# Two buffers for the experts' gelu values, and routing gates from the tanh of half a difference

## The chip, the cores and the metric

The kernel runs on all 8 cores of one Trainium2 chip. The metric is the device time in microseconds (us) of the slowest core, as the median of the runs. PE is TensorE, ACT is ScalarE, DVE is VectorE, POOL is GpSimd, SP is the queue that issues the large DMAs.

## The reference

Two blocks are added to x (2 sequences, 1024 tokens, 256 features). Cut to what matters here:

```python
x = x + _L0_ffn_ref(_L0_cond_ref(cond, x, ...), gate_w, w1, b1, w2, b2)   # a GRU over the sequence, then 14 experts
x = x + _L1_ffn_ref(_L1_cond_ref(x, cond, weight), w_gate, w_up, w_down)  # a conditioned mix, then a quantized FFN

# _L0_ffn_ref, E = 14 experts of 256 -> 512 -> 256
logits = x @ gate_w.T
probs = softmax(logits)
top2_p, top2_i = top_k(probs, 2)
w = top2_p / maximum(top2_p.sum(-1), 1e-10)
hh = gelu(einsum('nd,edf->nef', x, w1) + b1)          # the exact gelu
all_out = einsum('nef,efd->ned', hh, w2) + b2
result = clip(x + w[:, 0:1] * all_out[n, top2_i[:, 0]] + w[:, 1:2] * all_out[n, top2_i[:, 1]], -100, 100)
```

Every expert is computed for every token; the two gates of a token that are not zero pick two of the 14 results. Of the softmax, after the division by the sum of the two highest, only the difference of the two highest logits is left: the second highest has the share 1 / (1 + exp(best - second)), which is 0.5 + 0.5 tanh((second - best) / 2), and the highest has the rest.

## The kernel before, in words

A core owns 256 tokens (TOK, in NT = 2 tiles of 128) and computes everything for them. The program has three stages. The GRU is solved in a loop of passes that ends at about 108 us; its last part gives hT, the tokens' states transposed, as two fp16 parts (hT_hi, hT_lo) and in fp32 (hT_all). The 14 experts follow, up to about 195 us, and then the mix and the quantized FFN, up to about 216 us.

**Splitting.** A product of fp32 numbers is made of three fp16 products. Weights of an expert lie in `raw(e)` (one of 8 slots, loaded by SP). `high(e, which)` on ACT writes the high part of w1 (which = 0) or w2 (which = 1) into `w_split_sb`, `low(e, which)` on DVE the remainder (L1454 to L1458). There are two halves of `w_split_sb`, for even and odd e.

**One expert, by engine.** PE: `up(e, half)` (L610 to L622) makes two of the four column groups of hidden values in PSUM, 12 matmuls for each half; `down(e)` (L624 to L642) makes 16 matmuls with the high part `hid_hi` (L635), waits for `hid_made` (e + 1) and makes 8 with the low part `hid_lo` (L640). ACT: `hidden(e)` (L940 to L953) for each half makes two gelus from PSUM into `hid` (fp32), and copies them to `hid_hi` (fp16). DVE: `hidden_low(e)` (L1449 to L1453) makes `hid_lo` = `hid` - `hid_hi` and signals `hid_made`; `accumulate(e)` (L1516 to L1522) adds gate times the result in PSUM to `acc`, in one instruction for each token tile.

**What orders it.** Every engine runs its list in the order in which it is written, and all waits are on semaphores. PE starts with up(0) and up(1), then for each e: down(e), up(e + 2). Ahead of the first expert ACT loads the exp table (L956), takes the exp of the logits' distance to the highest (L958), loads the gelu table (L959), and goes on with `hidden(0)`, `high(2, 0)`, `hidden(1)`, `high(3, 0)`. In `hidden(e)` there is one fp32 buffer `hid`, so the gelus of e wait until DVE has made `hid_lo` of e - 1:

```python
act.wait_ge(s["up_made"], 2 * e + half + 1)
if e:
    act.wait_ge(s["hid_made"], e)
```

DVE's list between the loop and the second expert is: `low_after(1)`, the logits' three instructions (L1462 to L1464), `low_after(3)` (both L1305), `hidden_low(0)`, four instructions on the exponentials (L1468 to L1471), `low(2, 0)` (L1457), 16 small instructions that choose the two experts and make the gates (L1473 to L1488), one for `gate_dn` (L1492), `hidden_low(1)`, `low(3, 0)`. `chained` gives each small instruction a semaphore and waits for it ahead of the next.

**The base.** The gates are transposed on PE after down(1) (`turn_gates`, L660), copied by ACT after `hidden(2)` (L975), and `base()` (L666, L668) between the two halves of up(3) makes gates times b2, plus the tokens' states, in PSUM. DVE copies it into `acc` (L1537) and then adds the results of experts 0 and 1. down(2) waits for `acc_made` of expert 0, since it writes the same bank.

POOL waits for `gate_made` and then makes the mix weights (L327, L328). SP waits for `hid_made` 2 before it loads the weights of experts 8 and 9. In the rounds e = 2 to 7 DVE also makes one sum of magnitudes (`magnitudes`, L1496) for the later quantization.

Of the kernel before, what the change touches and what calls it, by code (L numbers as in the profile page):

```python
# [5 lines left out]
P = 128  # L6
# [3 lines left out]
KF = FF // P  # L10
# [67 lines left out]
def build(nc, a):  # L78
    ctx = ExitStack()
    with ctx:  # L80
# [97 lines left out]
        hid = cut(room, 2064, KF * TOK).rearrange("p (f t) -> p f t", f=KF)  # L178
# [12 lines left out]
        lg, dl, ex, pr, pr2, eq, cd, sel1, sel, gate, gate_dn = (by_expert(i) for i in range(11))  # L191
        st = cut(room, 8310, 8 * NT).rearrange("p (i n) -> p i n", i=8)
# [33 lines left out]
        def p_dn(e, t):  # L226
# [15 lines left out]
            "loop_done", "late_low", "hi_made", "lo_made", "gelu_made", "hid32_made", "logits_made", "gchain", "ex_asked", "ex_made",  # L242
# [60 lines left out]
        def _(pool):  # L303
# [21 lines left out]
            pool.wait_ge(s["gate_made"], 1)  # L325
# [15 lines left out]
        def _(pe):  # L341
# [302 lines left out]
            def last_down():  # L644
# [6 lines left out]
                for t in range(NT):  # L651
                    for f in range(KF):
                        last = mm(p_dn(e, t), hid[:, f, t * P:(t + 1) * P], w2[:, f], start=(f == 0), stop=(f == KF - 1),
                                  skip_group_check=True)
# [82 lines left out]
        def _(act):  # L737
# [202 lines left out]
            def hidden(e):  # L940
                for half in range(2):
                    act.wait_ge(s["up_made"], 2 * e + half + 1)
                    if e:
                        act.wait_ge(s["hid_made"], e)
                    if e > 1:
                        act.wait_ge(s["dn_made"], NT * (e - 1))
                    for f in (2 * half, 2 * half + 1):
                        A(hid[:, f], p_up[e % 2][half][:, f % 2 * TOK:(f % 2 + 1) * TOK], ACT.Gelu, bias=b1_sb[:, e, f:f + 1],  # L948
# [4 lines left out]
                    A(hid_hi[:, e % 2, 2 * half:2 * half + 2], hid[:, 2 * half:2 * half + 2], ACT.Copy).then_inc(s["hid32_made"], 1)  # L953
# [65 lines left out]
        def _(dve):  # L1019
# [421 lines left out]
            def chained(inst):  # L1441

                inst.then_inc(s["gchain"], 1)
                count[0] += 1
                dve.wait_ge(s["gchain"], count[0])

            row = lambda i: st[:, i].unsqueeze(2).broadcast_to([P, NT, NE])
            order = desc[:].unsqueeze(1).broadcast_to([P, NT, NE])
            def hidden_low(e):  # L1449
# [3 lines left out]
                V.tensor_tensor(hid_lo[:, e % 2], hid, hid_hi[:, e % 2], ALU.subtract).then_inc(s["hid_made"], 1)  # L1453
# [15 lines left out]
            chained(V.reciprocal(st[:, 2], st[:, 1]))  # L1469
            chained(V.tensor_tensor(pr[:], ex[:], row(2), ALU.mult))  # L1470
            chained(V.tensor_reduce(st[:, 3], pr[:], X, ALU.max))  # L1471
            low(2, 0)
            chained(V.tensor_tensor(eq[:], pr[:], row(3), ALU.is_equal))  # L1473
            chained(V.tensor_tensor(cd[:], eq[:], order, ALU.mult))
            chained(V.tensor_reduce(st[:, 4], cd[:], X, ALU.max))
            chained(V.tensor_tensor(sel1[:], order, row(4), ALU.is_equal))
            chained(V.scalar_tensor_tensor(out=pr2[:], in0=sel1[:], scalar=-2.0, in1=pr[:], op0=ALU.mult, op1=ALU.add))
            chained(V.tensor_reduce(st[:, 5], pr2[:], X, ALU.max))
            chained(V.tensor_tensor(eq[:], pr2[:], row(5), ALU.is_equal))
            chained(V.tensor_tensor(cd[:], eq[:], order, ALU.mult))  # L1480
            chained(V.tensor_reduce(st[:, 6], cd[:], X, ALU.max))
            chained(V.tensor_tensor(sel[:], order, row(6), ALU.is_equal))
            chained(V.tensor_tensor(sel[:], sel[:], sel1[:], ALU.add))
            chained(V.tensor_tensor(st[:, 7], st[:, 3], st[:, 5], ALU.add))
            chained(V.tensor_scalar(st[:, 7], st[:, 7], 1e-10, None, ALU.max))
            chained(V.reciprocal(st[:, 7], st[:, 7]))
            chained(V.tensor_tensor(gate[:], pr[:], sel[:], ALU.mult))
            V.tensor_tensor(gate[:], gate[:], row(7), ALU.mult).then_inc(s["gate_made"], 1)  # L1488
            dve.wait_ge(s["gate_made"], 1)


            chained(V.tensor_scalar(gate_dn[:], gate[:], 1.0 / W_SCALE, None, ALU.mult))  # L1492
# [185 lines left out]
```

## Time and profile before

| | us |
|---|---|
| time, median of 3 runs | 220.74 (220.19, 220.74, 221.34) |
| profiled execution, its own time | 219.23 |
| span of its slowest core (core 2) | 217.7 |
| spans of the 8 cores | 213.8 to 217.7 |
| PE busy | 175.6 (81%) |
| DVE busy | 171.1 (79%) |
| ACT busy | 153.9 (71%) |

The span runs from the first to the last instruction of a core; the profiled execution's own time is 1.5 us more than the longest of them, and the median of the runs 1.5 us more than that. Times in the rows are microseconds from the start of a core's span. PE's busy time is that of its matmuls, which overlap a little, so the distance from the start of one group to the start of the next is the better measure of what it costs.

### The profile page before, as it was taken

What the parts mean: (1) busy time and instruction counts of PE and PEld (TensorE: products, weight loads), DVE (VectorE), ACT (ScalarE), POOL (GpSimd) and SP (SyncE); (2) the same over time, 40 slices, a digit from 0 to 9 for tenths busy, and PEclk for the clock granted to TensorE, in tenths of its full rate; (3) what the DMA queues carried; (4) which work ended last, traced back from release to release, by engine and by line L of the source; (5) the groups of instructions that cost most, each with busy time, mean ns of one, the idle gap of its engine ahead of it and who ended that gap; (6) DMA issues with size and microseconds to landing.
All of it is one profiled execution on the core that took longest, in us unless ns stands there. A gap on an engine that the chain in (4) does not pass through costs nothing.

```text
span 217.7 us, 4428 instructions; the slowest of 8 cores (213.8 to 217.7 us)
## 1 busy us (share of the span) xinstructions
PE 175.6 (81%) x1345; PEld 137.5 (63%) x1345; DVE 171.1 (79%) x322; ACT 153.9 (71%) x289; POOL 9.4 (4%) x24
## 2 busy tenths in 40 slices
PE   0256987996998599675998869999999999994844
PEld 0236774665876388332786747888888888872322
DVE  0352988999878899999854659799999999865493
ACT  2034897886687887858778465899888799955561
POOL 5000000000000000000000070021000000000000
PEclk9999999999999999999699996999999999999788
DMA  4999994000195000000039329545400000000001
GB/s 115 255 312 323 284 309 178 0 3 2 39 316 226 0 5 2 0 3 0 0 104 324 157 84 345 176 175 205 179 5 0 0 3 0 3 0 2 2 0 48
DMA packets 4802, 22.75 MB, mean 104 GB/s; under 512 B 926, under 2 KB 1324, under 8 KB 2604
## 3 DMA queue, kind: packets, MB, share of 16 engines
q1 hardware_dynamic: 4636, 22.47, 31.4%
q8 instruction: 11, 0.18, 0.3%
q14 instruction: 11, 0.09, 0.2%
q10 hardware_dynamic: 144, 0.01, 0.0%
HBM read 22.21 MB, written 0.26 MB: 103 GB/s over the span
## 4 chain that ended last, share of the span: by engine, by line
PE 52%; DVE 17%; issue 12%; ACT 11%; DMA 3%; DVEq 1%; PEld 0%; ACTq 0%; PEldq 0%
PE bank L350 15%; PE bank L620 14%; PE bank L635 9%; PE bank L640 5%; ACT room L813 4%; DMA small<-in_small 3%; PE bank L345 2%; PE bank L446 2%; DVE room L1242 1%; DVE room L1272 1%; PE bank L432 1%; PE bank L716 1%; DVE room L1582 1%; ACT room L770 1%; ACT pre_room L780 1%
## 5 line engine op out<-in xcount | busy, mean ns | idle before, releaser
L350 PE MATMUL bank<-parts 128*128 128x256 f16 x216 | 31.2, 301 | 5.3 <-ACT parts L754 2.6
L620 PE MATMUL bank<-hT_hi,w_split_sb 128*128 128x256 f16 x224 | 34.5, 278 | 1.0 <-DVE w_split_sb L1457 1.0
L813 ACT ACTIVATE room<-bank,vb_act 128x256 f32<-128x256 f32 x64 | 25.8, 479 | 8.8 <-PE bank L350 8.5
L948 ACT ACTIVATE room<-bank,b_sb 128x256 f32<-128x256 f32 x56 | 23.2, 465 | 11.1 <-PE bank L620 6.1
L350 PEld LDWEIGHTS bank<-parts 128*128 128x128 f16 x216 | 22.7, 108 | 10.2 <-issue 5.7
L635 PE MATMUL bank<-w_split_sb,room 128*128 128x256 f16 x208 | 24.9, 273 | 0.9 <-ACT room L953 0.9
L620 PEld LDWEIGHTS bank<-hT_hi,w_split_sb 128*128 128x128 f16 x224 | 22.2, 100 | 4.3 <-issue 1.5
L635 PEld LDWEIGHTS bank<-w_split_sb,room 128*128 128x128 f16 x208 | 20.1, 98 | 4.2 <-issue 1.8
L1453 DVE TENSOR_TENSOR room<-room 128x1024 f16<-128x1024 f32 x13 | 15.9, 1224 | 8.7 <-ACT room L953 8.5
L620 PE MATMUL bank<-hT_lo,w_split_sb 128*128 128x256 f16 x112 | 21.9, 278 | 0.0
L1457 DVE SCALAR_TENSOR_TENSOR w_split_sb<-main,w_split_sb 128x1024 f16<-128x1024 f32 x16 | 19.1, 1217 | 0.2 <-DVE room L1471 0.2
L953 ACT ACTIVATE room<-room 128x512 f16<-128x512 f32 x26 | 16.4, 630 | 2.4
L350 PE MATMUL bank<-state,parts 128*128 128x256 f16 x128 | 17.9, 272 | 0.0
L938 ACT ACTIVATE w_split_sb<-main 128x1024 f16<-128x1024 f32 x16 | 16.3, 1040 | 0.0
L1117 DVE TENSOR_TENSOR_SCAN state<-rough_room 128x515 f16<-128x515 f16 x12 | 14.7, 1227 | 0.4 <-issue 0.3
L640 PE MATMUL bank<-w_split_sb,room 128*128 128x256 f16 x104 | 13.5, 273 | 1.5 <-DVE room L1453 1.5
L350 PEld LDWEIGHTS bank<-state,parts 128*128 128x128 f16 x128 | 12.4, 97 | 3.2
L1521 DVE SCALAR_TENSOR_TENSOR room<-bank,room 128x256 f32<-128x256 f32 x28 | 12.2, 475 | 2.3 <-PE bank L640 2.1
L350 PE MATMUL bank<-pre_room,parts 128*128 128x256 f16 x80 | 11.5, 271 | 3.0 <-DVE pre_room L1232 2.4
L620 PEld LDWEIGHTS bank<-hT_lo,w_split_sb 128*128 128x128 f16 x112 | 11.2, 100 | 1.5
L640 PEld LDWEIGHTS bank<-w_split_sb,room 128*128 128x128 f16 x104 | 10.1, 98 | 2.9 <-issue 1.7
L350 PEld LDWEIGHTS bank<-pre_room,parts 128*128 128x128 f16 x80 | 7.3, 96 | 6.7 <-issue 5.1
(200 smaller groups left out, 303.8 us busy)
## 6 DMA issues: line engine op xcount, KB each, us to landing
main<-in_w SPq DMA_DIRECT2D x10, 1024.0 KB, 12.6
head<-in_w SPq DMA_DIRECT2D x4, 1024.0 KB, 8.4
head<-in_first SPq DMA_DIRECT2D x6, 512.0 KB, 10.4
pre_room<-in_wgT SPq DMA_DIRECT2D x1, 1024.0 KB, 6.9
pre_room<-in_wuT SPq DMA_DIRECT2D x1, 1024.0 KB, 10.9
pre_room<-in_wdT SPq DMA_DIRECT2D x1, 1024.0 KB, 12.8
head<-in_first SPq DMA_DIRECT2D x1, 256.0 KB, 12.4
x_res<-in_x_res SPq DMA_DIRECT2D x1, 256.0 KB
```

The source lines that it names most:

```text
L350: last = mm(half_of(bank, m), weights[:, gt, k, m * P:(m + 1) * P], values[:, k], start=(first and k + m == 0), stop=True, skip_group_chec ...
L620: last = mm(p_up[e % 2][half][:, f % 2 * TOK:(f % 2 + 1) * TOK], w1_part(e, part)[:, k, f * P:(f + 1) * P], states[:, k], start=(i + k == ...
L635: mm(p_dn(e, t), hid_hi[:, e % 2, f, t * P:(t + 1) * P], w2_part(e, part)[:, f], start=(t + part + f == 0), stop=False, skip_group_check=True)
L640: last = mm(p_dn(e, t), hid_lo[:, e % 2, f, t * P:(t + 1) * P], w2_part(e, 0)[:, f], start=False, stop=(f == KF - 1), skip_group_check=True)
L813: last = A(values[:, SCANS[f"{p}{b}"] % 4, m], half_of(held(gt, b), m), func, bias=bias[:, gt * KD + m:gt * KD + m + 1], scale=scale)
L938: A(w_part(e, which, 0), w_raw(e, which), ACT.Copy, scale=W_SCALE).then_inc(s["hi_made"], 1)
L948: A(hid[:, f], p_up[e % 2][half][:, f % 2 * TOK:(f % 2 + 1) * TOK], ACT.Gelu, bias=b1_sb[:, e, f:f + 1], scale=1.0 / PRE_SCALE).then_inc(s ...
L953: A(hid_hi[:, e % 2, 2 * half:2 * half + 2], hid[:, 2 * half:2 * half + 2], ACT.Copy).then_inc(s["hid32_made"], 1)
L1117: V.tensor_tensor_scan(flat(state16[:, n % NBL])[:, 0:SPAN], flat(keep16[:, n % 3])[:, 0:SPAN], flat(taken16[:, n % 2])[:, 0:SPAN], 0.0, A ...
L1453: V.tensor_tensor(hid_lo[:, e % 2], hid, hid_hi[:, e % 2], ALU.subtract).then_inc(s["hid_made"], 1)
L1457: V.scalar_tensor_tensor(out=w_part(e, which, 1), in0=w_raw(e, which), scalar=W_SCALE, in1=w_part(e, which, 0), op0=ALU.mult, op1=ALU.subt ...
L1521: V.scalar_tensor_tensor(out=acc[:, t], in0=p_dn(e, t), scalar=(gate_dn if e < NE - 1 else gate)[:, t, e:e + 1], in1=acc[:, t], op0=ALU.mu ...
```

## The change

The gelus' values get a second buffer (room at column 0, free once the loop is over), so `hidden(e)` no longer waits for `hid_made`. The exp, its table load and the softmax go. DVE finds the best and the second logit from the logits themselves (ties go to the lower expert, by `order`, as before), ACT takes one Tanh on 128x2 numbers after `hidden(0)`, and DVE makes the two shares and the gates from it. Experts 0 and 1 are accumulated when they are ready, and the base is added to `acc` after them; expert 2 waits for that.

```diff
-        hid = cut(room, 2064, KF * TOK).rearrange("p (f t) -> p f t", f=KF)
+        hid = [cut(room, at, KF * TOK).rearrange("p (f t) -> p f t", f=KF) for at in (2064, 0)]
...
@@ POOL, and turn_gates on PE
-            pool.wait_ge(s["gate_made"], 1)
+            pool.wait_ge(s["gate_made"], NT)
...
-                pe.wait_ge(s["gate_made"], 1)
+                pe.wait_ge(s["gate_made"], NT)
...
@@ hidden(e) on ACT
                     act.wait_ge(s["up_made"], 2 * e + half + 1)
-                    if e:
-                        act.wait_ge(s["hid_made"], e)
                     if e > 1:
                         act.wait_ge(s["dn_made"], NT * (e - 1))
...
-            nc.scalar.preload_act_table_set("exp_and_others")
-            act.wait_ge(s["ex_asked"], 1)
-            A(ex[:], dl[:], ACT.Exp).then_inc(s["ex_made"], 1)
             nc.scalar.preload_act_table_set("gelu_and_others")
             act.wait_ge(s["ld_small"], 16 * 7)
             hidden(0)
+            act.wait_ge(s["behind_made"], 1)
+            A(lean[:], behind[:], ACT.Tanh, scale=0.5 / H_SCALE).then_inc(s["lean_made"], 1)
             high(*LATER[0])
             hidden(1)
             high(*LATER[1])
...
@@ DVE ahead of the experts
+            def after(*steps):
+                for step in steps:
+                    step.then_inc(s["gchain"], 1)
+                    count[0] += 1
+                dve.wait_ge(s["gchain"], count[0])
+
+            def placed(out, values, top):
+
+                for t in range(NT):
+                    yield V.scalar_tensor_tensor(out=out[:, t], in0=values[:, t], scalar=top[:, t:t + 1], in1=desc[:], op0=ALU.is_equal, op1=ALU.mult)
+
             low_after(1).then_inc(s["late_low"], 1)
             dve.wait_ge(s["logits_made"], 1)
-            chained(V.tensor_scalar(lg[:].rearrange("p n e -> p (n e)"), p_logits[:, 0:NT * NE], 1.0 / H_SCALE, None, ALU.mult))
-            chained(V.tensor_reduce(st[:, 0], lg[:], X, ALU.max))
-            V.tensor_tensor(dl[:], lg[:], row(0), ALU.subtract).then_inc(s["ex_asked"], 1)
+            logits_ = p_logits[:, 0:NT * NE].rearrange("p (n e) -> p n e", n=NT)
+            after(V.tensor_reduce(best[:], logits_, X, ALU.max), V.tensor_copy(lg[:], logits_))
+            after(*placed(place, lg, best))
+            after(V.tensor_reduce(at_best[:], place[:], X, ALU.max))
+            after(V.tensor_tensor(chosen[:], order, by_token(at_best), ALU.is_equal))
+            after(V.scalar_tensor_tensor(out=others[:], in0=chosen[:], scalar=-3e38, in1=lg[:], op0=ALU.mult, op1=ALU.add))
+            after(V.tensor_reduce(second[:], others[:], X, ALU.max))
+            V.tensor_tensor(behind[:], second[:], best[:], ALU.subtract).then_inc(s["behind_made"], 1)
+            after(*placed(place_2, others, second))
             low_after(3).then_inc(s["late_low"], 1)
+            after(V.tensor_reduce(at_second[:], place_2[:], X, ALU.max))
+            after(V.tensor_tensor(chosen_2[:], order, by_token(at_second), ALU.is_equal))
             hidden_low(0)
-            dve.wait_ge(s["ex_made"], 1)
-            chained(V.tensor_reduce(st[:, 1], ex[:], X, ALU.add))
...
             low(2, 0)
-            chained(V.tensor_tensor(eq[:], pr[:], row(3), ALU.is_equal))
...
-            V.tensor_tensor(gate[:], gate[:], row(7), ALU.mult).then_inc(s["gate_made"], 1)
...
+            dve.wait_ge(s["lean_made"], 1)
+            after(V.tensor_scalar(best_share[:], lean[:], -0.5, 0.5, ALU.mult, ALU.add),
+                  V.tensor_scalar(second_share[:], lean[:], 0.5, 0.5, ALU.mult, ALU.add))
+            after(V.tensor_tensor(gate_1[:], chosen[:], by_token(best_share), ALU.mult))
+            for t in range(NT):
+                V.scalar_tensor_tensor(out=gate[:, t], in0=chosen_2[:, t], scalar=second_share[:, t:t + 1], in1=gate_1[:, t],
+                                       op0=ALU.mult, op1=ALU.add).then_inc(s["gate_made"], 1)
+            dve.wait_ge(s["gate_made"], NT)
+            after(V.tensor_scalar(gate_dn[:], gate[:], 1.0 / W_SCALE, None, ALU.mult))
...
@@ accumulate(e) on DVE
-                    if e:
-                        dve.wait_ge(s["acc_made"], NT * (e - 1) + t + 1)
+                    if e == 0:
+                        V.tensor_scalar(acc[:, t], p_dn(e, t), gate_dn[:, t, e:e + 1], None, ALU.mult).then_inc(s["acc_made"], 1)
+                        continue
+                    dve.wait_ge(s["acc_made"], NT * (e - 1) + t + 1)
+                    if e == 2:
+                        dve.wait_ge(s["base_taken"], 1)
...
+            accumulate(0)
             for e in range(1, NE):
...
+                accumulate(e)
                 if e == 1:
                     dve.wait_ge(s["base_made"], 1)
-                    V.tensor_copy(acc.rearrange("p n d -> p (n d)"), p_base[:, 0:NT * D]).then_inc(s["base_taken"], 1)
-                    dve.wait_ge(s["base_taken"], 1)
-                    accumulate(0)
-                accumulate(e)
+                    dve.wait_ge(s["acc_made"], 2 * NT)
+                    both = acc.rearrange("p n d -> p (n d)")
+                    V.tensor_tensor(both, p_base[:, 0:NT * D], both, ALU.add).then_inc(s["base_taken"], 1)
```

## Rows read from the trace of the kernel before

**Rows 1.** The page's first part: busy us (share of span), instructions.

```profile
PE 175.6 (81%) x1345; PEld 137.5 (63%) x1345; DVE 171.1 (79%) x322; ACT 153.9 (71%) x289; POOL 9.4 (4%) x24
```

**Rows 2.** Core 2, the chain that ended last: start us, us, what.

```profile
120.62 0.20 DVE room L1474
```

**Rows 3.** Core 2, timeline of PE: start us, us, work, [idle before it <- releaser].

```profile
110.65 0.60 PE L620 MATMUL bank<-hT_hi,w_split_sb 128*128 128x256 f16 x4
...
116.90 1.91 PE L635 MATMUL bank<-w_split_sb,room 128*128 128x256 f16 x16 [0.85 <-ACT room L953]
...
120.67 0.60 PE L620 MATMUL bank<-hT_hi,w_split_sb 128*128 128x256 f16 x4 [0.99 <-DVE w_split_sb L1457]
...
126.67 1.03 PE L640 MATMUL bank<-w_split_sb,room 128*128 128x256 f16 x8 [1.47 <-DVE room L1453]
...
127.92 0.60 PE L620 MATMUL bank<-hT_hi,w_split_sb 128*128 128x256 f16 x4
...
132.83 1.06 PE L620 MATMUL bank<-hT_hi,w_split_sb 128*128 128x256 f16 x4
...
135.39 2.00 PE L635 MATMUL bank<-w_split_sb,room 128*128 128x256 f16 x16
```

**Rows 4.** Core 2, timeline of PE, one expert in the steady part: up(4), down(3), up(5).

```profile
138.09 0.60 PE L620 MATMUL bank<-hT_hi,w_split_sb 128*128 128x256 f16 x4
...
140.71 1.91 PE L635 MATMUL bank<-w_split_sb,room 128*128 128x256 f16 x16
...
142.46 1.04 PE L640 MATMUL bank<-w_split_sb,room 128*128 128x256 f16 x8
...
143.33 0.60 PE L620 MATMUL bank<-hT_hi,w_split_sb 128*128 128x256 f16 x4
```

**Rows 5.** Core 0, timeline of PE: the base's first instruction and the next after it.

```profile
129.86 0.67 PE L666 MATMUL bank<-b_sb,room 14*128 14x256 f32 x2 [0.70 <-ACT room L975]
...
132.27 0.60 PE L620 MATMUL bank<-hT_hi,w_split_sb 128*128 128x256 f16 x4
```

**Rows 6.** Core 2, timeline of ACT: the loop's end to the fourth expert's gelus.

```profile
109.46 1.28 ACT L956 ACT_TABLE_LOAD   x1
...
113.74 0.84 ACT L948 ACTIVATE room<-bank,b_sb 128x256 f32<-128x256 f32 x2
...
116.66 1.04 ACT L938 ACTIVATE w_split_sb<-main 128x1024 f16<-128x1024 f32 x1
...
118.18 0.84 ACT L948 ACTIVATE room<-bank,b_sb 128x256 f32<-128x256 f32 x2 [0.48 <-DVE room L1453]
...
126.68 0.84 ACT L948 ACTIVATE room<-bank,b_sb 128x256 f32<-128x256 f32 x2 [4.54 <-DVE room L1453]
...
139.78 0.84 ACT L948 ACTIVATE room<-bank,b_sb 128x256 f32<-128x256 f32 x2 [0.52 <-PE bank L620]
```

**Rows 7.** Core 2, timeline of DVE: the loop's end to the accumulation of experts 0, 1.

```profile
111.34 0.18 DVE L1462 TENSOR_SCALAR room<-bank 128x28 f32<-128x28 f32 x1
...
116.86 1.23 DVE L1453 TENSOR_TENSOR room<-room 128x1024 f16<-128x1024 f32 x1 [3.62 <-ACT room L953]
...
119.19 1.23 DVE L1457 SCALAR_TENSOR_TENSOR w_split_sb<-main,w_split_sb 128x1024 f16<-128x1024 f32 x1 [0.17 <-DVE room L1471]
...
125.27 1.26 DVE L1453 TENSOR_TENSOR room<-room 128x1024 f16<-128x1024 f32 x1 [0.17 <-DVE room L1492]
...
134.15 1.66 DVE L1521 SCALAR_TENSOR_TENSOR room<-bank,room 128x256 f32<-128x256 f32 x4 [0.18 <-DVE room L1537]
```

**Rows 8.** Core 5, timeline of PE: its first up matmul and its down(2).

```profile
111.74 0.60 PE L620 MATMUL bank<-hT_hi,w_split_sb 128*128 128x256 f16 x4
...
135.84 1.91 PE L635 MATMUL bank<-w_split_sb,room 128*128 128x256 f16 x16 [1.19 <-DVE room L1521]
```

**Rows 9.** Span and mean granted clock of one core.

```profile
core 5: 217.3 us, clock 0.957
```

**Rows 10.** Core 2, busy us by stretch: PE, PEld, DVE, ACT, POOL; PEclk; DMA share; GB/s.

```profile
132.00:134.00 2.00, 2.00 (x11) 1.63 (x11) 1.96 (x3) 1.19 (x3) 0.00 (x0) 0.54 1.08 430
```

More of the change, by code:

```diff
@@ L190, in build @@
         by_expert = lambda i: cut(room, 8000 + i * NT * NE, NT * NE).rearrange("p (n e) -> p n e", n=NT)
-        lg, dl, ex, pr, pr2, eq, cd, sel1, sel, gate, gate_dn = (by_expert(i) for i in range(11))
-        st = cut(room, 8310, 8 * NT).rearrange("p (i n) -> p i n", i=8)
+        lg, others, place, place_2, chosen, chosen_2, gate_1, gate, gate_dn = (by_expert(i) for i in range(9))
+        best, second, at_best, at_second, behind, lean, best_share, second_share = (cut(room, 8310 + NT * i, NT) for i in range(8))
         wabs = cut(room, 8370, 6).rearrange("p (h i) -> p h i", h=2)
@@ L241, in build @@
             "moved_s", "worst_s", "flag_summed", "far_made", "limit_pe", "limit_act", "limit_dve",
-            "loop_done", "late_low", "hi_made", "lo_made", "gelu_made", "hid32_made", "logits_made", "gchain", "ex_asked", "ex_made",
+            "loop_done", "late_low", "hi_made", "lo_made", "gelu_made", "hid32_made", "logits_made", "gchain", "behind_made", "lean_made",
             "gate_made", "gateT_made", "gateT_copied", "base_made", "base_taken", "up_made", "hid_made", "dn_made", "acc_made", "clip_made", "x1_made",
@@ L652, in last_down @@
                     for f in range(KF):
-                        last = mm(p_dn(e, t), hid[:, f, t * P:(t + 1) * P], w2[:, f], start=(f == 0), stop=(f == KF - 1),
+                        last = mm(p_dn(e, t), hid[e % 2][:, f, t * P:(t + 1) * P], w2[:, f], start=(f == 0), stop=(f == KF - 1),
                                   skip_group_check=True)
@@ L947, in hidden @@
                     for f in (2 * half, 2 * half + 1):
-                        A(hid[:, f], p_up[e % 2][half][:, f % 2 * TOK:(f % 2 + 1) * TOK], ACT.Gelu, bias=b1_sb[:, e, f:f + 1],
+                        A(hid[e % 2][:, f], p_up[e % 2][half][:, f % 2 * TOK:(f % 2 + 1) * TOK], ACT.Gelu, bias=b1_sb[:, e, f:f + 1],
                           scale=1.0 / PRE_SCALE).then_inc(s["gelu_made"], 1)
@@ L952, in hidden @@
                     act.wait_ge(s["gelu_made"], KF * e + 2 * half + 2)
-                    A(hid_hi[:, e % 2, 2 * half:2 * half + 2], hid[:, 2 * half:2 * half + 2], ACT.Copy).then_inc(s["hid32_made"], 1)
-            nc.scalar.preload_act_table_set("exp_and_others")
-            act.wait_ge(s["ex_asked"], 1)
-            A(ex[:], dl[:], ACT.Exp).then_inc(s["ex_made"], 1)
+                    A(hid_hi[:, e % 2, 2 * half:2 * half + 2], hid[e % 2][:, 2 * half:2 * half + 2], ACT.Copy).then_inc(s["hid32_made"], 1)
             nc.scalar.preload_act_table_set("gelu_and_others")
@@ L1439, in _ @@
             count = [0]
[L1441 to L1447, printed above, removed]
+            by_token = lambda v: v[:].unsqueeze(2).broadcast_to([P, NT, NE])
             order = desc[:].unsqueeze(1).broadcast_to([P, NT, NE])
@@ L1452, in hidden_low @@
                     dve.wait_ge(s["dn_made"], NT * (e - 1))
-                V.tensor_tensor(hid_lo[:, e % 2], hid, hid_hi[:, e % 2], ALU.subtract).then_inc(s["hid_made"], 1)
+                V.tensor_tensor(hid_lo[:, e % 2], hid[e % 2], hid_hi[:, e % 2], ALU.subtract).then_inc(s["hid_made"], 1)
             def low(e, which):
@@ L1471, in _ @@
-            chained(V.tensor_reduce(st[:, 3], pr[:], X, ALU.max))
-            low(2, 0)
-            chained(V.tensor_tensor(eq[:], pr[:], row(3), ALU.is_equal))
[L1474 to L1485, printed above, removed]
@@ L1486, in _ @@
-            chained(V.reciprocal(st[:, 7], st[:, 7]))
-            chained(V.tensor_tensor(gate[:], pr[:], sel[:], ALU.mult))
-            V.tensor_tensor(gate[:], gate[:], row(7), ALU.mult).then_inc(s["gate_made"], 1)
-            dve.wait_ge(s["gate_made"], 1)
-            chained(V.tensor_scalar(gate_dn[:], gate[:], 1.0 / W_SCALE, None, ALU.mult))
+            low(2, 0)
+            dve.wait_ge(s["lean_made"], 1)
+            after(V.tensor_scalar(best_share[:], lean[:], -0.5, 0.5, ALU.mult, ALU.add),
+                  V.tensor_scalar(second_share[:], lean[:], 0.5, 0.5, ALU.mult, ALU.add))
```

2 lines of the change are left out of this document (removed).

## The prediction

> **What bounds the kernel now.** I began with the page's busy times [rows 1]: PE 81%, DVE 79%, ACT 71%. No engine is full, so the shares decide nothing; the reader should go to the stretch that the change touches, from the loop's end (about 110 us) to down(2) at 135.39. The chain of waits is the next view. In this stretch it runs through the small gate instructions on DVE, of which one stands here [rows 2], and not through PE. The timelines say where PE stood still. On core 2 PE starts its first up matmul at 110.65 and down(2) at 135.39, and on the way shows idles of 0.85 us (for the copy of expert 0's gelus), 0.99 (for `low(2, 0)`) and 1.47 (for `hidden_low(1)`) [rows 3], then 0.70 for the copied gates and 1.19 for `accumulate(0)`, seen best on cores 0 and 5 [rows 5, 8]. ACT shows the cause of the largest: the gelus of expert 2 start at 126.68 after 4.54 us of idleness released by `hidden_low(1)` [rows 6], and that stands at 125.27 behind the 16 small instructions [rows 7]. From down(3) on things differ: up, down high and down low follow without a gap, 138.09 to 143.33, 5.24 us for an expert [rows 4]. There PE bounds, and whatever the transition gives, the rest hands on unchanged.
>
> **What PE must do.** From [rows 4]: two halves of up take 140.71 - 138.09 = 2.62, so one 1.31; the high matmuls of down 1.75, the low ones 0.87. Down's low part and the gates' transposes together take 127.92 - 126.67 = 1.25 [rows 3], so the transposes 0.38. The base takes 132.27 - 129.86 = 2.41 at full clock [rows 5]. Without any wait, from the first up matmul to down(2): 4 halves 5.24, down(0) 2.62, up(2) 2.62, down(1) 2.62, transposes 0.38, half of up(3) 1.31, base 2.41, other half 1.31: **18.51 us**. Before it took 135.39 - 110.65 = 24.74 on core 2. So at most 6.23 us can go there. The question is which wait remains. I put the changed lists on core 2's times.
>
> **ACT.** Removed: the exp, one of two table loads of 1.28 [rows 6], and the wait for `hid_made`. The load left over ends at 109.46 + 1.28 = 110.74, before there is anything to read. Gelus start 139.78 - 138.09 = 1.69 after their half of up starts [rows 4, 6], so at 112.34, where they stood at 113.74. `hidden(e)` takes 116.66 - 113.74 = 2.92: `hid_hi` of expert 0 is whole at about 115.3, ahead of PE, which comes to down(0) at 115.89. The Tanh is new; it is on 128x2 numbers, and I bound it by 0.1 below and by a 128x256 gelu, 0.42 (half of 0.84 for two), above; I take 0.2, as it is nearer to nothing. `high(2, 0)` then ends at 115.3 + 0.2 + 1.04 = 116.5, `hidden(1)` at 119.5 (its first gelu waited for DVE until 118.18 and no longer does), `high(3, 0)` at 120.5. Expert 2's gelus can start at 118.51 + 1.69 = 120.5, six microseconds earlier. ACT then waits about a microsecond for the transposes, which PE makes at 123.75; the copy is there at about 124.6, and PE wants it after half of up(3), at 125.44. Slack 0.8.
>
> **DVE.** A chained small instruction costs 0.29: 16 of them lie between 120.62 [rows 2] and 125.27 [rows 7], 4.65 in all. The trace has no chained STT of 128x14 with a scalar of its own and no small reduce from PSUM; below I bound each by 0.18, the busy time of L1462, above by 0.45, half more than the step. I take 0.29, since what a step costs is mostly the wait, not the elements, and the second of a pair adds 0.18. From 111.34, where the logits' first instruction starts: three pairs 1.41, four singles 1.16, `behind` 0.1, in all 2.67, up to 114.0. `low_after(3)`, formerly earlier, is now behind them; at 1.23, like its twin at 119.19 [rows 7], up to 115.2. Only down(1) needs it. Two singles, 115.8. `hidden_low(0)` ends at 117.05, where PE wants it at 115.89 + 1.75 = 117.64: slack 0.6. `low(2, 0)` ends at 118.3, and up(2) is due at 118.51: slack 0.2, the tightest of all. Then two pairs and two singles, 1.5, and the gates are there at 119.8, where before they were only just ahead of 125.27; `hidden_low(1)` ends at 121.0, for down(1)'s low part due at 122.88, and `low(3, 0)` at 122.3, for up(3) due at 124.13. All the small instructions are then under PE's work.
>
> **The rest.** `accumulate(0)` moves ahead of the base: four such instructions took 1.66 [rows 7], so two 0.8, done at 123.1 where down(2) wants it at 129.16. A copy and two of the four go from behind the base; one 128x512 addition comes. Costing between nothing and twice those four, it delays only expert 2's accumulation, five microseconds later, so I cost it at nothing; the cover is down(2) and up(4). POOL starts earlier by the same 5 us; its products are read in round 4. SP's loads of experts 8 and 9, behind `hid_made` 2, go out at 121 instead of 126.6, while the last three large loads end; nobody reads them for 25 us. Nothing of it is late.
>
> **The sum.** Core 2: 6.23 us less. Core 5 leaves the loop later, at 111.74, with down(2) at 135.84 [rows 8]; there 18.51 give 130.25, so 5.59 less, and 217.3 [rows 9] becomes 211.7, while core 2 comes to 211.5. Cores whose PE is early against DVE are held a little by `low(2, 0)`, and they are not the last ones. The slowest span goes from 217.7 to 211.7, 6.0 less. Profiled execution: 219.23 - 6.0 = 213.2. The median of the runs is 1.5 above the profiled execution, and I take the same distance: 220.74 - 6.0 = **214.7**.
>
> **A rule against the trace.** One exp-to-gelu switch cost 1.28 us: the gelus start at 113.74, as the second load ends. The Trainium skill, ScalarE: Activation LUTs, section What ACT_TABLE_LOAD costs, states about 2.66 us for a switch, a drain included; here no such drain shows. By it the remaining load would end at 112.1, still before 112.34, and the sum would stay. It matters for the second rival.
>
> **Rivals.**
> 1. *DVE's new forms are dear.* At 0.45 for each of 9 steps ahead of `low(2, 0)`, it ends 1.4 later, and up(2) is late by 1.2 on core 2. Core 5 has some 0.6 more slack: its first up matmul is 1.09 later than core 2's, its down(2), which DVE sets, only 0.45 [rows 3, 8]. Then about 1 us of the gain is lost: 215.7. For: slack of only 0.2. Against: the chain's steps all measure 0.29 though they differ in kind. 8%.
> 2. *The change doesn't do what it says: the Tanh brings two loads back*, one to its set and one back to gelu's. By the rows 2 x 1.28 = 2.56 ahead of `high(2, 0)`: it ends at 119.1, `low(2, 0)` at 120.4, and up(2) starts 2.0 late; all later terms have that much slack or keep it: 216.7. For: the trace shows Tanh only in the GRU, with another table. Against: the diff loads one. 3%. The Trainium skill, same page, section Table sets, names tanh with the exp and the sigmoid sets, and by its 2.66 for each the rival would give 219.4; it also says that a function missing from the set runs at full speed, which would cost nothing.
> 3. *The late stage draws badly.* Runs of the same kernel differ by 1.15 us, and which core ends last changes. If the gain falls on cores that aren't last, only 5 us are seen: 215.8. 7%.
> 4. *Slower: the half clock.* Before, core 2 was granted 0.54 from 132 to 134 [rows 10], half of up(3) and the start of the next taking 135.39 - 132.83 = 2.56 instead of 1.31 [rows 3]. That followed a stretch in which PE had stood still repeatedly. If the denser stretch should instead bring the lower level (1.2 of 2.4 GHz) on in the experts' steady part and hold it, every microsecond of PE's work costs one more; from 7.1 us of work on it is slower than before by over 0.5%, and 10 us of work make 214.7 + 10 = 224.7. For: the clock does move in this kernel. Against: it was granted wholly where PE had no gaps. 2%.
>
> **How the numbers follow.** The forecast itself, no wait of PE but slivers, has 80%; its own range is 213.7 to 215.7, from a gain of 5.6 (core 5 alone counts) to 6.2 and half a microsecond of run spread on either side, rounded outward. To hold 8 in 10 with the bounds of DVE's steps and rivals 1 to 3, the range is 213.4 to 216.7. What a measurement of this kernel can tell from no change is about 0.5%, 1.1 us. Forecast and rivals 1 to 3 are all faster by more: 0.97. Within 0.5%: 0.01, for a mixture of rivals. Slower: 0.02.
>
> **What would show it.** In the changed profile on a core like core 2: gelus of expert 0 at 112.3, a single table load ahead of the experts, DVE's small instructions split by `low_after(3)`, `hidden_low(1)` at about 119.8, down(2) 18.5 to 19 us after the first up matmul, and 5.24 for an expert after that. Wrong would be: an idle of PE over 0.5 us ahead of up(2) (rival 1), loads around the Tanh (2), a down(2) that is early and an end that isn't (something after it takes the gain), or a PEclk near 0.5 between 110 and 190 (4).

## The result, and the profile after

| | before | after |
|---|---|---|
| time, median (runs) | 220.81 us (4) | 214.06 us (4; 213.5 to 214.3) |
| ratio | | 0.9692, 95% interval 0.9660 to 0.9724 |
| profiled execution, its own time | 219.23 us | 214.05 us |
| span of the slowest core | 217.7 us (core 2) | 212.5 us (core 5) |
| mean span of the 8 cores | 216.3 us | 210.4 us |

The kernel is 6.75 us faster; 214.7 was forecast, with 6.0 of gain. Below, times are medians of the fast runs; four of the kernels had one run in a slower state, which is left out. The page of the changed kernel shows as little as the one of before did [rows 1]: PE's share rises by one point, since it does the same in less time. The clock row of the slices has no dip in the experts.

```profile
PE 173.2 (82%) x1345; PEld 136.3 (64%) x1345; DVE 170.1 (80%) x317; ACT 152.4 (72%) x288; POOL 9.4 (4%) x24
...
PEclk9999999999999999999999999999999999998875
```

The timeline of PE on core 2 is the one to put beside [rows 3]. It starts 0.66 earlier in the span than before, so 0.66 is to be taken from every date of the prediction. From the first up matmul, 109.99, to down(2), 128.45, are **18.46 us**, and no row between them shows an idle; before it was 24.74.

```profile
109.99 0.60 PE L620 MATMUL bank<-hT_hi,w_split_sb 128*128 128x256 f16 x4
...
115.22 1.91 PE L635 MATMUL bank<-w_split_sb,room 128*128 128x256 f16 x16
...
117.84 0.60 PE L620 MATMUL bank<-hT_hi,w_split_sb 128*128 128x256 f16 x4
...
120.46 1.91 PE L635 MATMUL bank<-w_split_sb,room 128*128 128x256 f16 x16
...
128.45 1.91 PE L635 MATMUL bank<-w_split_sb,room 128*128 128x256 f16 x16
```

ACT, beside [rows 6]: one load; the first gelus wait 1.54 us for PE, not for a table; the Tanh takes 0.19; the gelus of expert 1 follow `high(2, 0)` at once, and those of expert 2 start at 119.47 instead of 126.68.

```profile
108.74 1.28 ACT L954 ACT_TABLE_LOAD   x1
...
111.56 0.84 ACT L946 ACTIVATE room<-bank,b_sb 128x256 f32<-128x256 f32 x2 [1.54 <-PE bank L620]
...
114.48 0.19 ACT L958 ACTIVATE room<-room 128x2 f32<-128x2 f32 x1
...
115.52 0.82 ACT L946 ACTIVATE room<-bank,b_sb 128x256 f32<-128x256 f32 x2
...
119.47 0.84 ACT L946 ACTIVATE room<-bank,b_sb 128x256 f32<-128x256 f32 x2
```

DVE, beside [rows 7]: the first logits' instruction, `low_after(3)`, `hidden_low(0)`, `low(2, 0)` and `hidden_low(1)`, the last now at 118.94, where it stood at 125.27.

```profile
110.61 0.18 DVE L1465 TENSOR_REDUCE room<-bank 128x2 f32<-128x28 f32 x1
...
113.40 1.23 DVE L1302 SCALAR_TENSOR_TENSOR w_split_sb<-main,w_split_sb 128x1024 f16<-128x1024 f32 x1
...
115.18 1.23 DVE L1444 TENSOR_TENSOR room<-room 128x1024 f16<-128x1024 f32 x1 [0.17 <-DVE room L1475]
...
116.33 1.22 DVE L1448 SCALAR_TENSOR_TENSOR w_split_sb<-main,w_split_sb 128x1024 f16<-128x1024 f32 x1
...
118.94 1.26 DVE L1444 TENSOR_TENSOR room<-room 128x1024 f16<-128x1024 f32 x1 [0.17 <-DVE room L1486]
```

Core 5, now the slowest, is not like core 2. Its PE starts up only 0.41 us after the table load began (core 2: 1.25), so DVE is late against it. The low part of down(0) waits 0.26 for `hidden_low(0)`, and up(2) a further 0.21. Groups of matmuls overlap by 0.16 to 0.17 (down's high part is busy for 1.91 and the next group starts after 1.75), and this overlap is lost at each of the two waits, so up(2) comes 0.79 late, and down(2) is 19.25 us after the first up matmul. The second row names ACT, since an ACT copy ended last before it; what up(2) needs is `low(2, 0)`, which ended at 118.50 on this core, and PE follows 0.25 later, as in [rows 3, 7].

```profile
110.10 0.60 PE L620 MATMUL bank<-hT_hi,w_split_sb 128*128 128x256 f16 x4
...
117.28 1.22 DVE L1448 SCALAR_TENSOR_TENSOR w_split_sb<-main,w_split_sb 128x1024 f16<-128x1024 f32 x1
...
117.50 1.03 PE L640 MATMUL bank<-w_split_sb,room 128*128 128x256 f16 x8 [0.26 <-DVE room L1444]
...
118.75 0.60 PE L620 MATMUL bank<-hT_hi,w_split_sb 128*128 128x256 f16 x4 [0.21 <-ACT room L951]
```

**Where the time came from.** Distances were read from the PE timelines of all 8 cores: from the first up matmul to down(2), from down(2) to the first matmul of the last expert's down, and from there to the end. In all profiles a core's PE starts up at one of three distances behind ACT's table load, which I call early (0.4 us), middle (1.2 to 1.35) and late (2.6 to 2.8). The expectations below say late for the last two kinds together.

| us | before | after |
|---|---|---|
| first up to down(2), late cores | 24.10 (cores 4, 5) | 18.46 (core 4) |
| the same, middle cores | 24.74 (core 2) | 18.46 to 18.49 (five cores) |
| the same, early cores | 25.29 to 25.30 (five cores) | 19.25, 19.26 (cores 5, 1) |
| the same, mean of 8 | 24.93 | 18.66 |
| down(2) to the last expert, mean of 8 | 56.21 (56.06 to 56.60) | 56.02 (56.01 to 56.02) |
| from there to the end, mean of 8 | 26.2 | 26.6 |

By the means the stretch gives 6.26 us and the rest of the experts 0.19, together 6.45. About 0.3 of it is the mix: five early cores before, two after. Each kind compared with its own, early cores gain 6.03, late ones 5.64, and with the mix of before the mean is 5.97, so the sum is 6.2 to 6.45. Both lie inside the interval of the ratio, which is 6.1 to 7.5 us. The mean span fell by only 5.9, since the last stage took 0.4 longer in this profile. That stage varies from run to run with its clock: on core 5 it took 25.4 before and 27.1 after, and on core 7 of the kernel with two buffers alone, where the clock stayed at 1.00 in the six microseconds in which core 5 before had 0.72 and 0.71, 24.9. So from here on the times say how much reached the slowest core, and the distances, which repeat to some hundredths on cores of one kind, say what a part of the change did.

### The profile page after: what moved, and what is told of

It reads as the page before. It is cut to its first block, busy times and chain, and to the rows that moved or that the text cites. A ratio compares the mean times of both kernels' runs of the same rounds, so it can differ in the third digit from the quotient of the medians.

```text
span 212.5 us, 4388 instructions; the slowest of 8 cores (208.5 to 212.5 us)
## 1 busy us (share of the span) xinstructions
PE 173.2 (82%) x1345; PEld 136.3 (64%) x1345; DVE 170.1 (80%) x317; ACT 152.4 (72%) x288; POOL 9.4 (4%) x24
## 2 busy tenths in 40 slices
DMA packets 4801, 22.74 MB, mean 107 GB/s; under 512 B 926, under 2 KB 1324, under 8 KB 2604
## 4 chain that ended last, share of the span: by engine, by line
PE 61%; DVE 14%; issue 10%; ACT 9%; DMA 3%; DVEq 1%; PEld 0%; ACTq 0%; PEldq 0%
PE bank L350 18%; PE bank L620 17%; PE bank L635 10%; PE bank L640 5%; ACT room L813 4%; DMA small<-in_small 3%; PE bank L345 2%; PE bank L446 2%; DVE room L1239 1%; PE bank L432 1%; PE bank L716 1%; PE bank L425 1%; DVE room L1581 1%; DVE room L1269 1%; PE bank L733 1%
## 5 line engine op out<-in xcount | busy, mean ns | idle before, releaser
L350 PE MATMUL bank<-parts 128*128 128x256 f16 x216 | 30.2, 295 | 5.0 <-ACT parts L754 2.4
L620 PE MATMUL bank<-hT_hi,w_split_sb 128*128 128x256 f16 x224 | 33.6, 273 | 0.2 <-ACT room L951 0.2
L620 PE MATMUL bank<-hT_lo,w_split_sb 128*128 128x256 f16 x112 | 21.4, 273 | 0.0
L1519 DVE SCALAR_TENSOR_TENSOR room<-bank,room 128x256 f32<-128x256 f32 x26 | 11.4, 475 | 2.2 <-PE bank L640 2.2
```

Of the source, the lines that this page charges most:

```text
L350: last = mm(half_of(bank, m), weights[:, gt, k, m * P:(m + 1) * P], values[:, k], start=(first and k + m == 0), stop=True, skip_group_chec ...
L620: last = mm(p_up[e % 2][half][:, f % 2 * TOK:(f % 2 + 1) * TOK], w1_part(e, part)[:, k, f * P:(f + 1) * P], states[:, k], start=(i + k == ...
L1519: V.scalar_tensor_tensor(out=acc[:, t], in0=p_dn(e, t), scalar=(gate_dn if e < NE - 1 else gate)[:, t, e:e + 1], in1=acc[:, t], op0=ALU.mu ...
```

## The experiments

My theory: PE's idle before down(2) was the whole gain, and most of it hung on the small gate instructions ahead of `hidden_low(1)`. Rivals: the second buffer gives half of it; the table load gives its 1.28 us; or DVE, not PE, now sets the stretch.

**The level.** The changed kernel again, as the neighbour of the next three.

> The changed kernel unchanged, as the level for the other three kernels of this group. Both theories: 214.06 us within 0.4, down(2) 18.5 us after the first up matmul on the cores whose PE leaves the loop late, 19.25 on those whose PE is early.

Measured: 214.14 us (ratio 0.9712, 0.9679 to 0.9746). Seven cores show 18.47 to 18.49, one, the only early one, 19.25.

**One gelu buffer.**

```diff
-        hid = [cut(room, at, ...) for at in (2064, 0)]
+        hid = [cut(room, at, ...) for at in (2064, 2064)]
...
                     act.wait_ge(s["up_made"], 2 * e + half + 1)
+                    if e:
+                        act.wait_ge(s["hid_made"], e)
```

> The second gelu buffer is undone, the new gates stay. My theory (the 16 gate steps ahead of hidden_low(1) were the wait, the buffer only lets ACT wait less): hidden(1) now waits for hidden_low(0), which ends 0.9 us after hidden(1) started; hidden(2) waits for hidden_low(1), about 1.3 us; all of it has more slack than that ahead of PE's dates, so down(2) moves by at most 0.2 us and the time is 214.1 to 214.4. Rival (the buffer carries about half of the gain, as the 4.54 us wait of ACT suggests): 217 or more.

Measured: 214.66 us (ratio 0.9712, 0.9683 to 0.9741), a little over the 214.1 to 214.4 that I gave. The stretch is 18.46 to 18.54, on the two early cores 19.31, so at most 0.08 longer; down(2) to the last expert 56.06 to 56.09, so 0.04 to 0.07 longer. ACT does wait for DVE again, 0.96 and 0.53 on core 0:

```profile
114.45 0.84 ACT L948 ACTIVATE room<-bank,b_sb 128x256 f32<-128x256 f32 x2 [0.96 <-DVE room L1446]
...
118.94 0.84 ACT L948 ACTIVATE room<-bank,b_sb 128x256 f32<-128x256 f32 x2 [0.53 <-DVE room L1446]
```

Both waits lie under PE's work. With the short gate chain the second buffer is worth a tenth of a microsecond. The rival, half of the gain, falls.

**The base first.** Only the order of the accumulation goes back (inside `accumulate` the lines of before return too; not shown).

```diff
-            accumulate(0)
             for e in range(1, NE):
...
-                accumulate(e)
                 if e == 1:
                     dve.wait_ge(s["base_made"], 1)
-                    ...
-                    V.tensor_tensor(both, p_base[:, 0:NT * D], both, ALU.add).then_inc(s["base_taken"], 1)
+                    V.tensor_copy(acc.rearrange("p n d -> p (n d)"), p_base[:, 0:NT * D]).then_inc(s["base_taken"], 1)
+                    dve.wait_ge(s["base_taken"], 1)
+                    accumulate(0)
+                accumulate(e)
```

> Only the order of the accumulation is put back: the base is copied first, then experts 0 and 1 are added. My theory: down(2) waits again for accumulate(0), which now stands behind the base, 1.19 us as cores 0 and 5 showed before, and the time is 215.0 to 215.4. Rival (the wait came from the late base and is gone with it): no change, 214.1.

Measured: 215.01 us (ratio 0.9723, 0.9690 to 0.9756). The stretch is 19.33 on the late core, 19.35 on the middle one and 20.12 on early ones: 0.86 longer, of which PE's row shows 0.69 as idle and the rest is the lost overlap. I had expected 1.2; the wait is back, and smaller by 0.50. In the kernel before, DVE came to the copy of the base only 0.77 us after PE had left the base (133.04 on core 0, PE's next row 132.27 [rows 5]), as `hidden_low(2)` and two lows stood late ahead of it; here it comes 0.27 after (129.22, PE 128.95). The first row is of core 0 of the kernel before, the others are of core 6 of this one.

```profile
133.04 0.68 DVE L1537 COPY room<-bank 128x512 f32<-128x512 f32 x1
...
126.51 0.69 PE L666 MATMUL bank<-b_sb,room 14*128 14x256 f32 x2
...
129.22 0.69 DVE L1531 COPY room<-bank 128x512 f32<-128x512 f32 x1
...
131.12 1.91 PE L635 MATMUL bank<-w_split_sb,room 128*128 128x256 f16 x16 [0.69 <-DVE room L1515]
```

**`low_after(3)` later.**

```diff
-            low_after(3).then_inc(s["late_low"], 1)
...
             low(2, 0)
+            low_after(3).then_inc(s["late_low"], 1)
             dve.wait_ge(s["lean_made"], 1)
```

> low_after(3) goes from ahead of hidden_low(0) to behind low(2, 0). My theory (on cores whose PE is early, DVE's list ahead of low(2, 0) still holds up(2) by 0.8 us): that wait goes, down(2) is 18.5 us after the first up matmul on every core, cores 1 and 5 of the profiled run would gain 0.8, the others nothing, and the time falls by 0.2 to 0.6, to 213.5 to 213.9. Rival (hidden_low(1), now 1.2 later with 1.3 to spare, becomes late, or early cores never are the last): no change or up to 0.3 slower.

Measured: 213.97 us beside 214.14 for the level (ratio 0.9716, 0.9679 to 0.9752). In the distances the theory holds on all 8 cores: 18.46 or 18.47, also on the four early ones, as core 7, whose `low(2, 0)` now starts at 113.16 and whose up(2) is on time at 114.97. In the time nothing can be told: a difference of 0.17 is less than the runs' spread, the 0.2 to 0.6 that I gave isn't shown, and to gain by it the core that ends last must be an early one.

```profile
107.11 0.60 PE L620 MATMUL bank<-hT_hi,w_split_sb 128*128 128x256 f16 x4
...
113.16 1.22 DVE L1448 SCALAR_TENSOR_TENSOR w_split_sb<-main,w_split_sb 128x1024 f16<-128x1024 f32 x1
114.29 1.22 DVE L1302 SCALAR_TENSOR_TENSOR w_split_sb<-main,w_split_sb 128x1024 f16<-128x1024 f32 x1
114.97 0.60 PE L620 MATMUL bank<-hT_hi,w_split_sb 128*128 128x256 f16 x4
```

**Two buffers alone, on the kernel before** (each use of `hid` becomes `hid[e % 2]`; not shown).

```diff
@@ the kernel before
-        hid = cut(room, 2064, KF * TOK)...
+        hid = [cut(room, at, KF * TOK)... for at in (2064, 0)]
...
-                    if e:
-                        act.wait_ge(s["hid_made"], e)
```

> The kernel before with the second gelu buffer alone; exp, both loads, the 16 gate steps and the order of the accumulation stay. My theory: hidden_low(1) and so down(1)'s low part are where they were (1.47 us idle), but the gelus of expert 2 no longer wait behind it, so the copied gates and the base come 0.7 to 0.9 us earlier, and the time is 219.8 to 220.2 against 220.8. Rival (the buffer frees ACT by 4.5 us and gives most of the gain): 217 or less.

Measured: 218.64 us against 220.49 (ratio 0.9900, 0.9868 to 0.9932), so 1.85 less, where I had given 0.6 to 1.0. The stretch is 24.28 on early cores, 23.08 and 23.09 on late ones: 1.0 us shorter. The base no longer waits for the gates, which was derived, and that is 0.70 of idle; DVE reaches the copy of the base earlier too, and the idle ahead of down(2) falls from 1.19 to 0.92. down(1)'s low part still shows its 1.47 idle behind DVE. In the means of the cores the stretch is 1.16 shorter, the rest of the experts 0.19, and the last stage, 25.5 for 26.2, 0.6. The edit doesn't touch that stage, which differs like this between profiles. So 1.1 to 1.35 of the 1.85 are the edit's by the distances, the rest isn't shown to be.

```profile
123.80 1.03 PE L640 MATMUL bank<-w_split_sb,room 128*128 128x256 f16 x8 [1.47 <-DVE room L1451]
125.15 0.37 ACT L973 ACTIVATE room<-bank 14x256 f32<-14x256 f32 x1 [2.71 <-PE bank L660]
```

So the buffer gives 1.0 to the stretch with the long chain and at most 0.1 with the short one: the parts aren't additive.

**A second table load.**

```diff
+            nc.scalar.preload_act_table_set("exp_and_others")
             nc.scalar.preload_act_table_set("gelu_and_others")
```

> The changed kernel with a second table load of 1.28 us right ahead of the one it has, tied to nothing. On late cores the gelus of expert 0 waited 1.54 us for PE, so nothing moves; on early cores they waited 0.70, so they start 0.6 later, with slack 0.3 ahead of down(0). My theory: 214.0 to 214.4. Rival (the load saved is worth its 1.28 us): 215.3. With the page's 2.66 us for a switch the gelus would start 1.1 late on late cores: 214.5 to 215.

Measured: 214.24 us (ratio 0.9727, 0.9700 to 0.9754). Seven cores keep 18.47 to 18.49, one has 19.27. The load saved is worth nothing by itself. What held the gelus of expert 0 before, by [rows 6], was that the exp waited for the logits and the second load for the exp; no run here tries that wait alone.

**Eight more small steps.** The reduce for `at_best` is made nine times.

```diff
             after(V.tensor_reduce(at_best[:], place[:], X, ALU.max))
+            after(V.tensor_reduce(at_best[:], place[:], X, ALU.max))
... (the added line stands eight times)
```

> The changed kernel with the reduce for at_best made nine times instead of once, 8 more chained steps of 0.29 us = 2.3 us ahead of hidden_low(0). My theory (DVE's list up to low(2, 0) has 0.3 us of slack on late cores and none on early ones): late cores lose 2.0, early ones 2.3, and the time is 216.0 to 216.4. Rival (PE's own work sets the end with room to spare): under 1 us.

Measured: 216.53 us (ratio 0.9835, 0.9805 to 0.9866), just over the 216.0 to 216.4 that I gave. The four middle cores have 20.75 to 20.78, 2.3 us longer, and the late one 20.35, 1.9 longer. On middle cores the chain ahead of `low(2, 0)` is paid one for one; I had expected 2.0. The three early cores have 22.74, 22.79 and 23.22. Without the steps they would have 19.25, so 2.3 of it is the steps, and 1.2, 1.2 and 1.7 come on top. On these the granted clock fell, as on core 4 in the stretch of up(2) (start, length, PE, PEld, DVE, ACT, POOL, then PEclk, DMA share, GB/s):

```profile
116.00:118.00 2.00, 0.38 (x4) 0.10 (x1) 1.72 (x4) 1.91 (x4) 0.00 (x0) 1.00 0.86 233
118.00:120.00 2.00, 1.03 (x8) 0.71 (x8) 2.00 (x4) 1.91 (x5) 0.00 (x0) 1.00 0.97 397
120.00:122.00 2.00, 1.82 (x10) 1.34 (x11) 1.50 (x7) 0.51 (x1) 0.88 (x2) 0.59 0.75 315
122.00:124.00 2.00, 2.00 (x12) 1.42 (x11) 2.00 (x3) 1.00 (x3) 1.98 (x1) 0.56 0.04 16
```

PE had stood still for 2.6 of four microseconds, then worked almost without a gap at 0.59 and 0.56, near the lower of its two levels (1.2 of 2.4 GHz). Core 1 of the same run, which stood still for 1.8 us of the same four, kept 1.00 and lost 2.3.

**The Tanh with two loads,** my second rival.

```diff
+            nc.scalar.preload_act_table_set("exp_and_others")
             A(lean[:], behind[:], ACT.Tanh, scale=0.5 / H_SCALE).then_inc(s["lean_made"], 1)
+            nc.scalar.preload_act_table_set("gelu_and_others")
```

> The changed kernel with the exp table loaded ahead of the Tanh and gelu's table loaded behind it, my second rival of the prediction. By 1.28 us for each load, high(2, 0) ends 2.56 later and low(2, 0) follows it: up(2) starts 2.0 late on late cores and about 1.8 on early ones, where DVE was late already; 215.9 to 216.3. By 2.66 us for each, 218.6 to 219.2. If loads hide beside other work: 214.1.

Measured: 216.14 us (ratio 0.9809, 0.9779 to 0.9838). Seven cores have 20.66 or 20.67, which is 2.2 longer on middle and late ones and 1.4 on early ones; the eighth, core 7, a middle one, has 22.33 and had its clock fall as above, which cost it 1.7. ACT's rows on core 0 give the price: the Tanh starts 0.02 after the load ends, and `high(2, 0)` 0.01 after the next.

```profile
114.73 1.28 ACT L958 ACT_TABLE_LOAD   x1
...
116.03 0.20 ACT L959 ACTIVATE room<-room 128x2 f32<-128x2 f32 x1
...
116.25 1.28 ACT L960 ACT_TABLE_LOAD   x1
...
117.54 1.06 ACT L938 ACTIVATE w_split_sb<-main 128x1024 f16<-128x1024 f32 x1
```

A switch costs 1.28 to 1.30 us here. The 2.66 us of the Trainium skill, ScalarE: Activation LUTs, section What ACT_TABLE_LOAD costs, would have given 218.6 or more; the measurement decides against it for this stretch.

**The gates alone,** one buffer and the base first (both edits above together).

> Of the change only the gates and the single table load: one gelu buffer, and the base copied ahead of experts 0 and 1. If the parts add up (one buffer cost 0.05 us from the first up matmul to down(2), the old order 0.85), down(2) stands 19.4 us after the first up matmul on late cores and 20.2 on early ones, against 24.1 and 25.3 before, and the time is 215.0 to 215.6: the gates carry 4.7 to 5.1 us of the stretch. Rival (the buffer and the gates stand in for each other, so that without both the wait of hidden(2) comes back): 22 or more.

Measured: 214.38 us (ratio 0.9737, 0.9699 to 0.9775). The stretch is 19.48 to 19.57 on middle cores and 20.34 or 20.35 on early ones. The distances add up as derived: on early cores 25.29 before, 20.34 with the gates and the single load, 19.31 with the new order too (one gelu buffer, above), 19.25 with all, so 4.95, 1.03 and 0.06. The gates carry four fifths of the stretch's gain. The time is below the range that I gave; it lies between the 214.14 of a kernel whose stretch is 1.1 us shorter and the 215.01 of one whose stretch is about the same (base first), and so shows how little a median tells about one microsecond here.

**The order alone,** on the kernel before (the lines inside `accumulate` are not shown).

```diff
@@ the kernel before
+            accumulate(0)
             for e in range(1, NE):
...
+                accumulate(e)
                 if e == 1:
                     dve.wait_ge(s["base_made"], 1)
-                    V.tensor_copy(...)
-                    ...
-                    accumulate(0)
-                accumulate(e)
+                    ...
+                    V.tensor_tensor(both, p_base[:, 0:NT * D], both, ALU.add).then_inc(s["base_taken"], 1)
```

> The kernel before with the new order of the accumulation alone. The idle of 1.19 us ahead of down(2) goes, and nothing ahead of it moves: 22.8 to 22.9 us from the first up matmul to down(2) on late cores and 24.0 to 24.1 on early ones, and 219.3 to 219.7 against 220.6. Rival (low(2, 1) or something else is late next, as accumulate(0) now stands ahead of hidden_low(2)): no change.

Measured: 220.13 us against 220.37 (ratio 0.9971, 0.9943 to 1.0000). I had expected 219.3 to 219.7, and in the time the edit can't be told from nothing. Three cores do what was derived, 22.74 (late), 23.93 and 23.94 (early), 1.36 less than before. The other five, all middle ones, stand at 24.29 to 24.69 and have 56.2 to 56.5 behind down(2). A middle core of the kernel before without a fall of the clock would have 24.50, as its up(2) comes 0.79 sooner than an early one's, so 23.14 was to come here. Their clock fell, here on core 0, in the second half of the base and in up(3):

```profile
128.00:130.00 2.00, 1.40 (x7) 0.97 (x8) 1.63 (x2) 2.00 (x4) 0.00 (x0) 1.00 0.94 397
130.00:132.00 2.00, 2.00 (x11) 1.36 (x12) 2.00 (x3) 1.69 (x4) 0.00 (x0) 0.73 0.88 365
132.00:134.00 2.00, 2.00 (x11) 1.45 (x10) 1.34 (x3) 0.00 (x0) 0.00 (x0) 0.50 0.34 111
```

With what stands over 23.14 and over the 56.07 of the other cores, the half clock costs each of the five 1.6 to 1.7 us, more than the 1.36 that the edit gives.

## Why the prediction was right

**What bounds, and PE's sum.** Right: 18.51 was worked out for a stretch without waits and 18.46 measured. Two terms in it were off and nearly cancel, which is luck: the transposes take 0.22 and not 0.38, and the half of up(3) ahead of the base 1.41 and not 1.31. These dates on core 2, less 0.66, fit to 0.2: first gelus 111.7 (111.56), `hidden_low(0)` ending 116.4 (116.41), `low(2, 0)` ending 117.6 (117.55), `hidden_low(1)` 119.1 (118.94), the copied gates 123.9 (123.93). The gelus of expert 2 were put at 120.5, but 118.51 + 1.69 is 120.2, and they came at 119.47, which is 120.13 there. The steady part hands the gain on, 56.02 after against 56.07 before on cores whose clock stayed at 1.00.

**DVE's small forms** cost what was taken: 0.29 a step, 0.05 to 0.20 for the second of a pair. One step in the chain took 0.50 on every core, at the same place with another instruction there in the kernel of eight more steps; why, I can't say. `low(2, 0)` was the tightest date, as forecast, and eight more steps showed that it is paid at once. Its slack of 0.2 left out that PE starts 0.25 after the end of the DVE instruction it waits for (120.42 and 120.67 in [rows 7, 3]), so on a middle core there was none.

**The step that missed** is the remark that cores whose PE is early "are held a little by `low(2, 0)`, and they are not the last ones". They lose 0.79, not a little. The size could have been read: slack was worked out on core 2, whose PE starts 1.19 after the table load, and five of the eight cores before started 0.4 after it, so each date of PE is 0.79 sooner against DVE there. And core 5, the last of the profiled execution, was one of them: 19.25 where 18.51 stood. Its last stage took 27.1 us, where 25.4 came from core 5's rows of before, and its loop ended 1.6 us sooner. 0.7 and 1.7 less 1.6 are the 0.8 by which the profiled execution took 214.05 and not 213.2.

**The distance from the profiled execution to the median,** taken as 1.5, was nearly nothing after (214.05 and 214.06). It missed in the other direction, and so the forecast median was close by two errors that cancel in part. That the gain of 6.0 is so near the 5.97 of like cores is partly luck too: it was put together from the late core 5, whose kind gained 5.64 where 5.59 was worked out, and from core 2's span, 0.4 us the longer before. The bounds named for the forecast's own range, 5.6 to 6.2 and half a microsecond, give 214.0 to 215.6 and not 213.7.

**What the sum did not name** is the clock. The rows of 0.54 on core 2 [rows 10] were used for a rival and not as a loss that would go; the part of it ahead of down(2) was inside the 24.74, and so counted. Before, three of eight cores had it (1, 2 and 6); after, none. Of the 0.19 behind down(2) it explains 0.14. The other 0.05 is the second buffer: without a fall of the clock this distance is 56.06 to 56.09 in the four kernels with one buffer, and 56.01 to 56.04 in the eight with two.

**The rivals.** The dear DVE forms didn't come; their mechanism, a late `low(2, 0)`, did on early cores, at 0.79 us and by another cause, the phase of PE; the two idles there sum to 0.47, just under the 0.5 named as the sign of this rival. The reload gives 216.14 where 216.7 was written: its 2.0 was 2.2 on middle cores, but stood on a forecast 0.6 above what was measured. The half clock in the experts' steady part was not seen after the change; in the three kernels above it came in the transition, where PE had waited before.

## What to carry to other kernels

Sum the bounding engine's own work from start to start, from steady rows; the stretch minus this sum is all that a change around it can give, and here the sum was right to 0.05 us. A named wait is not a gain: the 4.54 us of ACT behind the single buffer were worth 1.0 us of the stretch before and 0.1 after, because what ACT waited for was itself held by the gate chain. Where eight cores end a loop at different phases, look at which engine is ahead on each, work the tightest slack out for every phase, and compare distances within cores of one phase, which repeat to some hundredths, when the median moves by half a microsecond of its own.

## What was not expected of the hardware

**A gap of PE has a second price.** Behind waits of PE the clock was granted at 0.50 to 0.6 for about 3 to 4 us, on some cores and not on others with the same program: three of eight with eight more steps (another 1.2 to 1.7 us each, behind one wait of 2.6), one with the reload (1.7, behind one of 2.0), five with the order alone (1.6 to 1.7, behind several waits of 0.7 to 1.5 with work between them). With the order alone these were the middle cores and with eight more steps the early ones, but with the reload one middle core of three, so the phase alone doesn't decide between the cores, and what does wasn't tried.

**DVE beside POOL.** In the kernel with `low_after(3)` later, `hidden_low(2)` took 1.98 or 1.99 us on all eight cores, where 1.23 is its time. It ran beside POOL's two-input instruction:

```profile
119.64 1.26 POOL L328 TENSOR_TENSOR room<-mix_rows,cond_bc 128x512 f32<-128x512 f32 x1
...
120.00 1.98 DVE L1444 TENSOR_TENSOR room<-room 128x1024 f16<-128x1024 f32 x1
```

On core 2 of the changed kernel, where it starts 0.97 after POOL's and overlaps 0.30 of it, it took 1.38; on core 4, where they don't overlap, 1.23. With one gelu buffer it is the other way round, here on core 0:

```profile
117.57 1.23 DVE L1446 TENSOR_TENSOR room<-room 128x1024 f16<-128x1024 f32 x1 [0.86 <-ACT room L953]
...
117.73 2.19 POOL L328 TENSOR_TENSOR room<-mix_rows,cond_bc 128x512 f32<-128x512 f32 x1
...
118.71 2.30 DVE L1450 SCALAR_TENSOR_TENSOR w_split_sb<-main,w_split_sb 128x1024 f16<-128x1024 f32 x1
```

POOL's starts 0.16 after `hidden_low(1)`, which keeps its 1.23, and takes 2.19 for 1.27; `low(3, 0)` then starts under POOL's and takes 2.30 for 1.21. The same stands on all eight cores, and on all eight with the gates alone. In each of these cases the one that started second took longer by the overlap less 0.12 to 0.15. POOL's one-input multiplies (L327) show it too: the two took 1.05 in these two kernels, where DVE did nothing beside them for most of that time, and 2.95 beside `hidden_low(1)` and `low(3, 0)` in the kernel before and the changed one. By these rows, one engine waits until the other has ended. The Trainium skill, Trainium Architecture — The Big Picture, section What this means for kernel authors, names the port pair that DVE and GpSimd share as the only contention among engines on SBUF, and calls it an exclusive lock; these rows agree with both. No edit was made that moves POOL's work alone, so the cause is read from the overlaps and not shown by an experiment.
